# A two-layer vision block on one core: the soft mixture's third layer as hi/lo products, its weights split share by share, and the scan's tables begun three units sooner

## Chip, core and metric

The kernel runs as one program on one core of a Trainium2 chip. The metric is the time of one execution in device microseconds; for the kernel before it is the median of three runs. Engines are named as in the profile: PE (matmuls) with PEld (its weight loads), DVE, ACT, POOL, and SP, which here issues most DMAs.

## What is computed

The reference is a two-layer block on x of shape (4, 256, 32, 32). Layer 0 is a selective scan in four directions over 512 channels with 16 states each, then a soft mixture of eight experts; layer 1 is a two-dimensional cosine transform, then a top-2 mixture of eight experts. The two parts that the change touches are these:

```python
def step(h, inp):                       # scan, L = 1024 tokens, N = 16 states
    x_l, dt_l, B_l, C_l = inp
    da = jnp.exp(dt_l[..., None] * A)
    h = da * h + (dt_l * x_l)[..., None] * B_l[:, :, None, :]
    y = jnp.einsum('bkdn,bkn->bkd', h, C_l)
    return (h, y)

w = jax.nn.softmax(feat @ Wr + br, axis=-1)          # soft mixture, E = 8
h = jnp.einsum('bfd,edh->bfeh', x, W1) + b1
h = jax.nn.relu(_bn(h, g1, be1, m1, v1))
h = jnp.einsum('bfeh,ehk->bfek', h, W2) + b2
h = jax.nn.relu(_bn(h, g2, be2, m2, v2))
y = jnp.einsum('bfeh,ehd->bfed', h, Wo) + bo
return jnp.einsum('bfed,fe->bfd', y, w)
```

## The kernel before

The program is a row of stages, each a block of its own that all engines enter and leave together: front, scan, mix, soft mixture, cosine transform, dispatch, experts, combine.

**Scan** (its stage, lines 430 to 1015). There are 64 groups: 4 images by 4 directions by 4 blocks of 128 channels. A group has 16 units, one for each state n, so there are 1024 units U. Four groups in a row share a direction; call them groups 0 to 3 of a direction. For each unit ACT makes the decay (`decay`, L851), the input comes from PE (a product with a diagonal table, L712) or, for five of the 16 states (`VN`), from POOL (L941), DVE scans (L999), and POOL (L948) or DVE (L1007) multiplies by the C row; PE adds the results up (L736). POOL also makes dt of the next group at unit 5 (`delta`, L925) from what ACT wrote just before: `softplus` at unit 2 (L819, L820), `softplus_exp` at unit 3 (L825), `softplus_ln` at unit 4 (L830). PE's diagonal tables of a direction are 80 small ACT operations (`table_op`, L806, 128x128 each), made anew for each of the 16 directions. From the second on they are handed out over `TAB_SPAN` units, an almost equal number per unit, beginning `TAB_AT` units into group 3 of the direction before: before, from unit 3 of group 3 over 25 units, to unit 11 of group 0 of the direction that uses them. Within unit U, ACT first makes the decay of unit U+2, then the pieces of softplus, then the tables.

**Soft mixture** (`soft_stage`, L1350). Tokens come in 8 chunks of 512, and each chunk goes through the eight experts: 64 steps s. The loop is skewed: in step s PE runs `first(s)`, `second(s-1)` and `third(s-2)`. The first two layers use a split of each fp32 number into hi (rounded to fp32r) and lo (the rest, fp32r): three products hi*hi, hi*lo, lo*hi, so 12 matmuls of 512 columns per layer and step. The third layer has 8 plain fp32 matmuls of 256 columns, each of which stands as two records in the trace (16 per step). ACT writes `relu1` twice (fp32 and hi) and `relu2` once; DVE makes the lo parts (`h1_lo`, L1582) and adds the expert's output into the sum (`add_step`, L1602, four operations). At the last expert of a chunk ACT (`tn_hi`, L1508) and DVE (`tn_lo`, L1573) split the next chunk's input `tns`, for which there is one buffer. The weights of layers 1 and 2 come as 8 loads of 512 KB into two buffers `raw`, are split by ACT (L1512) and DVE (L1577), and Wo comes as one load; PE waits for all of it before its first step (the three waits ahead of `image(0)`). SP then clears 10.5 MB of DRAM (`cleared_d`) with 40 DMAs of 256 KB from a zeroed tile, and stores the chunks.

The order on each engine is written out by hand, in the program's text.

## Time and profile before

| | |
|---|---|
| median of 3 runs | 4780.82 us (4780.71 to 4780.96) |
| the profiled execution | 4783.45 us, of which 4781.6 us are its span |
| busy over the span | PE 4145.8 us (87%), DVE 3584.3 (75%), POOL 3052.5 (64%), ACT 2970.9 (62%) |
| mean granted TensorE clock | 0.944 of full |

The profiled execution lies 2.6 us above the median. The span is that of the slowest core, here the only one; a time in the trace counts from the span's start. The scan takes 276 to 3108 us, the soft mixture 3307 to 3943 us.

### The profile page before, as it was taken

To read this page: it belongs to the slowest core of one execution; us is meant where nothing else is said; L and a number is where in the kernel's file an instruction comes from. 1 tells how busy PE (TensorE), PEld (TensorE's weight loads), DVE (VectorE), ACT (ScalarE), POOL (GpSimd) and SP (SyncE) were. 2 spreads that over 40 slices of the span, in tenths; PEclk is the share of its full clock that TensorE was granted. 3 is DMA by queue.
4 is the path that set the end of the run, shared out by engine and by line. 5 is a ranking of instruction groups with operands and counts; after the bars stand their busy time and mean duration, and the time that the engine had idled before them with its cause. 6 is when DMAs were issued, how large, how long until landed. Compare 5 with 4: busy or idle time off the path is not lost. (4 is left out here: it accounts for less than half of the span.)

```text
span 4781.6 us, 77472 instructions
## 1 busy us (share of the span) xinstructions
PE 4145.8 (87%) x29088; PEld 3649.1 (76%) x29088; DVE 3584.3 (75%) x3228; ACT 2970.9 (62%) x4882; POOL 3052.5 (64%) x1453
## 2 busy tenths in 40 slices
PE   8879989999988988998988998857999996099994
PEld 4468878888878888888888888746888876099994
DVE  5769999999999999999999999932333336177773
ACT  5567677677677677677677677543444444076772
POOL 0059999999999999999999999900000000644445
PEclk9989999999999999999999999976999997599996
DMA  3356676666666666776666676642100001355653
GB/s 115 167 201 233 215 236 231 216 230 231 225 228 228 224 226 225 229 236 222 227 228 222 231 235 212 202 176 90 65 10 5 9 10 37 125 214 207 218 215 112
DMA packets 288160, 857.04 MB, mean 179 GB/s; under 512 B 29290, under 2 KB 108018, under 8 KB 278882
## 3 DMA queue, kind: packets, MB, share of 16 engines
q1 hardware_dynamic: 270178, 747.75, 46.5%
...
## 5 line engine op out<-in xcount | busy, mean ns | idle before, releaser
L948 POOL TENSOR_TENSOR sc_hc<-sc_hst,sc_crow 128x1024 f32<-128x1024 f32 x704 | 1655.6, 2371 | 120.1 <-DVE sc_hst L999 106.3
L999 DVE TENSOR_TENSOR_SCAN sc_hst<-sc_da,sc_ring 128x1024 f32<-128x1024 f32 x704 | 1587.6, 2276 | 99.4 <-ACT sc_ring L851 36.5
L712 PE MATMUL sc_ring<-sc_table,sc_ut 128*128 128x128 f32 x10240 | 1288.7, 281 | 56.1 <-DVE sc_hc L1007 33.2
L712 PEld LDWEIGHTS sc_ring<-sc_table,sc_ut 128*128 128x128 f32 x10240 | 1224.5, 196 | 91.8 <-issue 90.9
L736 PE MATMUL sc_yps<-keep_identity,sc_hc 128*128 128x128 f32 x8192 | 1039.9, 276 | 220.5 <-POOL sc_hc L948 220.5
L736 PEld LDWEIGHTS sc_yps<-keep_identity,sc_hc 128*128 128x128 f32 x8192 | 915.6, 142 | 340.0 <-POOL sc_hc L948 259.2
L851 ACT ACTIVATE sc_da<-sc_dt,sc_nega 128x1024 f32<-128x1024 f32 x704 | 804.7, 1143 | 379.5 <-DVE sc_hst L999 378.6
L941 POOL TENSOR_TENSOR sc_dbx<-sc_dtx,sc_brow 128x1024 f32<-128x1024 f32 x320 | 759.4, 2373 | 260.5 <-DVE sc_dtx L980 260.5
L999 DVE TENSOR_TENSOR_SCAN sc_ring<-sc_ring,sc_dbx 128x1024 f32<-128x1024 f32 x320 | 729.2, 2279 | 48.3 <-POOL sc_dbx L941 44.1
L851 ACT ACTIVATE sc_ring<-sc_dt,sc_nega 128x1024 f32<-128x1024 f32 x320 | 355.7, 1112 | 244.0 <-DVE sc_hst L999 184.8
L1007 DVE TENSOR_TENSOR sc_hc<-sc_ring,sc_crow 128x1024 f32<-128x1024 f32 x320 | 391.9, 1225 | 28.7 <-issue 14.1
L806 ACT ACTIVATE sc_table<-keep_identity,sc_bt 128x128 f32<-128x128 f32 x1280 | 412.3, 392 | 0.0
L1850 POOL MEMSET dc_eps<- 128x1 f32 x1 | 0.1, 98 | 635.1 <-POOLq L1365 635.1
L2225 PE MATMUL mo_up<-mo_xt,mo_w13s 128*128 128x256 f32 (+1 forms) x2640 | 323.5, 283 | 13.3 <-DVE mo_xt L2301 13.3
L2225 PEld LDWEIGHTS mo_up<-mo_xt,mo_w13s 128*128 128x128 f32 (+1 forms) x2640 | 314.5, 188 | 18.6 <-DVE mo_w13s L2296 13.7
L2189 POOL TENSOR_TENSOR mo_w2s<-mo_w,mo_w2s 128x1536 fp32r<-128x1536 f32 x40 | 139.8, 3494 | 223.7 <-ACT mo_w2s L2256 223.7
L1523 ACT ACTIVATE so_h1f<-so_ap,so_bnt,so_bns 128x512 f32<-128x512 f32 x128 | 99.7, 779 | 273.4 <-PE so_ap L1433 263.1
L1602 DVE SCALAR_TENSOR_TENSOR keep_residual<-so_yp,keep_router,keep_residual 128x256 f32<-128x256 f32 (+1 forms) x256 | 111.4, 479 | 170.2 <-PE so_yp L1456 170.2
L1582 DVE TENSOR_TENSOR so_h<-so_h1f,so_h 128x512 fp32r<-128x512 f32 x128 | 88.7, 693 | 199.4 <-ACT so_h L1523 199.4
L1456 PE MATMUL so_yp<-so_wo,so_h 128*128 128x256 f32 x1024 | 231.2, 379 | 0.0
L1433 PE MATMUL so_ap<-so_tns,so_w 128*128 128x512 f32 x768 | 203.6, 415 | 26.8 <-issue 26.8
L2296 DVE TENSOR_TENSOR mo_w13s<-mo_w,mo_w13s 128x462 fp32r<-128x462 f32 x240 | 151.5, 633 | 100.0 <-ACT mo_w13s L2253 100.0
...
## 6 DMA issues: line engine op xcount, KB each, us to landing
sc_crow<-scratch_rows SPq DMA_DIRECT2D x1024, 512.0 KB, 4.9
sc_brow<-scratch_rows SPq DMA_DIRECT2D x80, 512.0 KB, 5.2
sc_src<-scratch_xc SPq DMA_DIRECT2D x64, 512.0 KB, 5.6
scratch_sorted<-so_zero SPq DMA_DIRECT2D x40, 256.0 KB, 5.2
mo_xr<-scratch_sorted SPq DMA_DIRECT2D x40, 256.0 KB, 2.8
scratch_y<-mo_yo SPq DMA_DIRECT2D x40, 256.0 KB
...
```

Source lines behind the costliest of these rows:

```text
L712: mm = pe.matmul(out[:, t * P:(t + 1) * P], ut[:, g % 2, t, :], table[:, r, t, :], start=True, stop=True)
L736: mm = pe.matmul(yps[:, t, :], hc[:, U % HCS, t * P:(t + 1) * P], ident[:], start=(n == 0 and t % 4 == 0), stop=(n == NST - 1), is_transpo ...
L806: op = act.activation(table[:, r, t, :], ident[:], ACT.Identity, scale=bt[:, kq % 2, t, n:n + 1])
L851: act.activation(out, dt[:, g % 2, :], ACT.Exp, scale=nega[:, k, c, n:n + 1]).then_inc(s_da, 1)
L941: pool.tensor_tensor(dbx[:, r % DBXS, :], dtx[:, g % 2, :], brow[:, v, :], ALU.mult).then_inc(s_db, 1)
L948: pool.tensor_tensor(hc[:, U % HCS, :], hst[:, grank(U) % HS, :], crow[:, U % CRING, :], ALU.mult).then_inc(s_hg, 1)
L999: dve.tensor_tensor_scan(ordered(out), ordered(decay), ordered(inputs), 0.0, ALU.mult, ALU.add).then_inc(s_h, 1)
L1007: dve.tensor_tensor(hc[:, U % HCS, :], tile("x", U), crow[:, U % CRING, :], ALU.mult).then_inc(s_hv, 1)
L1433: mm = pe.matmul(out, w12[k12][:, a, e, k, o * P:(o + 1) * P], x[:, b, k, :], start=(n == 0), stop=(n == len(terms) - 1))
L1456: mm = pe.matmul(yp[:, t, :], h2[:, e % 2, k, t * P:(t + 1) * P], wo[:, e, k, :], start=(k == 0), stop=(k == CB - 1))
L2225: mm = pe.matmul(up[0:size, q % BANKS, which, :], w13s[k2][:, a, col:col + size], xt[:, k2, b, c, :], start=(c == 0 and n == 0), stop=(c = ...
L2296: dve.tensor_tensor(w13s[k][:, 1, PIECE[q]], w13[k][:, PIECE[q]], w13s[k][:, 0, PIECE[q]], ALU.subtract).then_inc(s_wlo, 1)
```

## The change

Six things are edited.

1. `TAB_AT` goes from 3 to 0 and `TAB_SPAN` from 25 to 28: the tables begin three units sooner, at unit 0 of group 3, and end at the same unit.
2. The third layer has three fp32r products as the other two: 24 matmuls of 256 columns per step. `relu2` writes its result twice (fp32 into `h2f`, which lies in the part of `tn` that the first chunk no longer needs, and hi), and DVE has a new step `h2_lo`.
3. `h1lo` and `h2lo` have one buffer each; `h1_lo(s)` waits until `second(s-1)` is done, `h2_lo(s)` until `third(s-1)` is.
4. The weights of all three layers come in 24 shares of 256 KB, each loaded into one of two halves of `raw` once the share before the last is split. PE waits for each share where it first uses it; shares 0 to 3 are split ahead of step 0, and three more behind each of the steps 0 to 5, two behind step 6.
5. PE no longer waits for the first bias sum ahead of step 0.
6. The DRAM area is cleared by one DMA from a DRAM tensor of zeros (160 rows of 64 KB), issued behind the last share.

```diff
-    DT_AT, DELTA_AT, PRODUCT_AT, TURN_AT, XP_AT, BT_AT, TAB_AT, TAB_SPAN = 1, 5, 8, 10, (3, 6), 12, 3, 25
+    DT_AT, DELTA_AT, PRODUCT_AT, TURN_AT, XP_AT, BT_AT, TAB_AT, TAB_SPAN = 1, 5, 8, 10, (3, 6), 12, 0, 28
...
+    LAYERS = 3
+    RAWS = 2
+    SHARES = [range(LAYERS * (e + 1) + 1, min(LAYERS * (e + 2) + 1, LAYERS * NE)) for e in range(NE)]
...
-            for n, (k, part) in enumerate(PIECES):
-                if n >= 2:
-                    sp.wait_ge(s_wlo, n - 1)
-                sp.dma_start(raw[:, n % 2], (w1_d, w2_d)[k][:, part]).then_inc(s_raw[n % 2], 16)
-            sp.dma_start(wo[:], wo_d).then_inc(s_wo, 16)
-            sp.wait_ge(s_zero, 1)
-            parts = cleared_d.rearrange("(n p k) c -> n p (k c)", p=P, k=ROWS)
-            for n in range(parts.shape[0]):
-                sp.dma_start(parts[n], zero[:]).then_inc(s_clear, 16)
-            sp.wait_ge(s_clear, 16 * parts.shape[0])
+            for n in range(LAYERS * NE):
+                if n >= RAWS:
+                    sp.wait_ge(s_wlo, n - RAWS + 1)
+                sp.dma_start(raw[:, n % RAWS], (w1_d, w2_d, wo_d)[n % LAYERS][:, n // LAYERS]).then_inc(s_raw[n % RAWS], 16)
+            sp.dma_start(cleared_d, zeros_d).then_inc(s_clear, 16)
+            sp.wait_ge(s_clear, 16)
...
+            def split(i, e, layer):
+                if isinstance(i, int) and i == 0:
+                    pe.wait_ge(s_wlo, LAYERS * e + layer + 1)
...
-            def third(s, e):
-                pe.wait_ge(s_h2, 2 * s + 2 + 2)
+            def third(s, i, e):
+                split(i, e, 2)
+                pe.wait_ge(s_h2lo, 2 * s + 2 + 2)
                 for q in range(2):
                     pe.wait_ge(s_acc, 2 * s + q + 1)
                     for t in (2 * q, 2 * q + 1):
-                        for k in range(CB):
-                            mm = pe.matmul(yp[:, t, :], h2[:, e % 2, k, t * P:(t + 1) * P], wo[:, e, k, :],
-                                           start=(k == 0), stop=(k == CB - 1))
+                        terms = [(k, a, b) for k in range(CB) for a, b in PAIRS]
+                        for n, (k, a, b) in enumerate(terms):
+                            part = h2lo if a else h2[:, e % 2]
+                            mm = pe.matmul(yp[:, t, :], part[:, k, t * P:(t + 1) * P], w[2][:, b, e, k, :],
+                                           start=(n == 0), stop=(n == len(terms) - 1))
                     mm.then_inc(s_py, 1)
...
-            pe.wait_ge(s_acc0, 1)
-            pe.wait_ge(s_wlo, len(PIECES))
-            pe.wait_ge(s_wo, 16)
             image(0)
...
+            def weights_hi(shares):
+                for n in shares:
+                    e, k = divmod(n, LAYERS)
+                    act.wait_ge(s_raw[n % RAWS], 16 * (n // RAWS) + 16)
+                    act.activation(w[k][:, 0, e], raw[:, n % RAWS], ACT.Copy).then_inc(s_whi, 1)
             tn_hi(0)
+            weights_hi(range(LAYERS + 1))
...
                 for o in range(CB):
                     col = e * CB + o
                     act.wait_ge(s_pb, 2 * s + o + 1 + 4)
-                    act.activation(h2[:, e % 2, o, :], bp[:, o, :], ACT.Relu, scale=bns[:, 1, col:col + 1],
-                                   bias=bnt[:, 1, col:col + 1]).then_inc(s_h2, 1)
+                    act.wait_ge(s_h2lo, 2 * s + o + 1)
+                    for out in (h2f[:, o, :], h2[:, e % 2, o, :]):
+                        op = act.activation(out, bp[:, o, :], ACT.Relu, scale=bns[:, 1, col:col + 1],
+                                            bias=bnt[:, 1, col:col + 1])
+                    op.then_inc(s_h2, 1)
...
             def h1_lo(s, e):
+                dve.wait_ge(s_pb, 2 * s + 4)
...
+            def h2_lo(s, e):
+                dve.wait_ge(s_py, 2 * s + 4)
+                for o in range(CB):
+                    dve.wait_ge(s_h2, 2 * s + o + 1 + 2)
+                    dve.tensor_tensor(h2lo[:, o, :], h2f[:, o, :], h2[:, e % 2, o, :], ALU.subtract).then_inc(s_h2lo, 1)
...
                         h1_lo(s, e)
+                        if isinstance(i, int) and i == 0 and e + 1 < NE:
+                            weights_lo(SHARES[e])
                         if e == NE - 1 and not (isinstance(b, int) and b == B - 1 and half == 1):
                             tn_lo(i + 1)
...
+                        if begun or e >= 1:
+                            h2_lo(s - 1, (e - 1) % NE)
```

**ACT in the scan, from unit 0 of group 3 of the first direction.** Rows of the order are line, operation, output and input, size and count; `sc_da` and `sc_ring` at L851 are decays, `sc_yacc` is the drain of the group before, L819 to L830 are softplus. Before:

```order
L851 ACTIVATE sc_ring<-sc_dt,sc_nega 128x1024
L851 ACTIVATE sc_da<-sc_dt,sc_nega 128x1024
L870 ACTIVATE sc_yacc<-sc_yps 128x8x128
L851 ACTIVATE sc_da<-sc_dt,sc_nega 128x1024
L819 ACTIVATE sc_dtx<-sc_ring,sc_bdt 128x1024
L820 ACTIVATE sc_dt<-sc_ring,sc_bdt 128x1024
L860 ACTIVATE sc_su<-sc_ut,sc_bt 128x128
L851 ACTIVATE sc_ring<-sc_dt,sc_nega 128x1024
L825 ACTIVATE sc_dtx<-sc_dtx 128x1024
L860 ACTIVATE sc_su<-sc_ut,sc_bt 128x128
L806 ACTIVATE sc_table<-keep_identity,sc_bt 128x128 x3
L851 ACTIVATE sc_da<-sc_dt,sc_nega 128x1024
```

Now:

```order
L806 ACTIVATE sc_table<-keep_identity,sc_bt 128x128 x2
L851 ACTIVATE sc_da<-sc_dt,sc_nega 128x1024
L870 ACTIVATE sc_yacc<-sc_yps 128x8x128
L806 ACTIVATE sc_table<-keep_identity,sc_bt 128x128 x3
L851 ACTIVATE sc_da<-sc_dt,sc_nega 128x1024
L819 ACTIVATE sc_dtx<-sc_ring,sc_bdt 128x1024
L820 ACTIVATE sc_dt<-sc_ring,sc_bdt 128x1024
L860 ACTIVATE sc_su<-sc_ut,sc_bt 128x128
L806 ACTIVATE sc_table<-keep_identity,sc_bt 128x128 x3
L851 ACTIVATE sc_ring<-sc_dt,sc_nega 128x1024
L825 ACTIVATE sc_dtx<-sc_dtx 128x1024
L860 ACTIVATE sc_su<-sc_ut,sc_bt 128x128
```

Behind the decays of units 0, 1 and 2 stand two, three and three tables, where none stood; `softplus_ln` (L830) comes after eleven tables instead of three.

**ACT at the start of the soft mixture.** `so_tns` is the split of the first chunk, `so_w` a piece of the weights, `so_h1f` and `so_h` at L1523 are `relu1`. Before:

```order
L1508 ACTIVATE so_tns<-keep_normed 128x1024
L1512 ACTIVATE so_w<-so_raw 128x1024 x8
L1523 ACTIVATE so_h1f<-so_ap,so_bnt,so_bns 128x512
L1523 ACTIVATE so_h<-so_ap,so_bnt,so_bns 128x512
L1523 ACTIVATE so_h1f<-so_ap,so_bnt,so_bns 128x512
L1523 ACTIVATE so_h<-so_ap,so_bnt,so_bns 128x512
```

Now, from the set of shares behind step 0 on (L1515 splits a share, L1529 is `relu1`, L1540 is `relu2`, whose fp32 output `h2f` lies in `keep_normed`):

```order
L1515 ACTIVATE so_w<-so_raw 128x512 x3
L1529 ACTIVATE so_h1f<-so_ap,so_bnt,so_bns 128x512
L1529 ACTIVATE so_h<-so_ap,so_bnt,so_bns 128x512
L1529 ACTIVATE so_h1f<-so_ap,so_bnt,so_bns 128x512
L1529 ACTIVATE so_h<-so_ap,so_bnt,so_bns 128x512
L1540 ACTIVATE keep_normed<-so_bp,so_bnt,so_bns 128x512
L1540 ACTIVATE so_h<-so_bp,so_bnt,so_bns 128x512
L1540 ACTIVATE keep_normed<-so_bp,so_bnt,so_bns 128x512
L1540 ACTIVATE so_h<-so_bp,so_bnt,so_bns 128x512
L1515 ACTIVATE so_w<-so_raw 128x512 x3
```

All weights were split ahead of step 0; now three shares stand behind the relus of each of the first steps.

**DVE in the soft mixture's first steps.** L1590 splits a share, L1599 is `h1_lo`, L1605 `h2_lo`, L1624 `add_step`. Now:

```order
L1599 TENSOR_TENSOR so_h1lo<-so_h1f,so_h 128x512 x2
L1590 TENSOR_TENSOR so_w<-so_raw,so_w 128x512 x3
L1605 TENSOR_TENSOR so_h2lo<-keep_normed,so_h 128x512 x2
L1599 TENSOR_TENSOR so_h1lo<-so_h1f,so_h 128x512 x2
L1590 TENSOR_TENSOR so_w<-so_raw,so_w 128x512 x3
L1624 SCALAR_TENSOR_TENSOR keep_residual<-so_yp,keep_router,keep_residual 128x256 x4
L1605 TENSOR_TENSOR so_h2lo<-keep_normed,so_h 128x512 x2
```

`add_step` and `h2_lo` stand behind the three shares of their step; before, all of the weights' splits stood ahead of the first `h1_lo`.

## Rows read from the trace of the kernel before

**Rows 1.** Windows: length, busy us (x) of PE, PEld, DVE, ACT, POOL; clock, DMA share, GB/s.
```profile
276.00:3108.00 2832.00, 2557.10 (x20357) 2323.01 (x20356) 2661.81 (x1344) 2013.51 (x3198) 2679.41 (x1149) 0.98 0.67 224
3307.00:3340.00 33.00, 3.78 (x8) 2.50 (x8) 13.05 (x15) 11.06 (x12) 0.56 (x2) 0.50 0.61 206
3340.00:3943.00 603.00, 598.83 (x2616) 495.29 (x2616) 216.06 (x398) 283.78 (x391) 0.00 (x0) 0.99 0.07 24
```

**Rows 2.** Timeline of the soft mixture's start: start, length, instruction, idle before.
```profile
3308.31 22.15 SPq L1411 DMA_DIRECT2D so_raw<-W_in  x8
...
3309.59 3.78 PE L1483 MATMUL so_tp<-so_bo,keep_router_turned 8*128 8x256 f32 x8 [3.58 <-DMA so_bo<-bo_in]
...
3311.00 1.22 DVE L1573 TENSOR_TENSOR so_tns<-keep_normed,so_tns 128x1024 fp32r<-128x1024 f32 x1
...
3340.14 5.46 PE L1433 MATMUL so_ap<-so_tns,so_w 128*128 128x512 f32 x12 [26.76 <-issue]
```

**Rows 3.** DMA issues: KB each and median us from issue to landing.
```profile
mo_xr<-scratch_sorted SPq DMA_DIRECT2D x40, 256.0 KB, 2.8
...
so_raw<-W_in SPq DMA_DIRECT2D x8, 512.0 KB, 4.2
```

**Rows 4.** Timeline of one step of the soft mixture, PE and ACT.
```profile
3416.97 3.16 PE L1433 MATMUL so_ap<-so_tns,so_w 128*128 128x512 f32 x12
...
3418.85 0.78 ACT L1523 ACTIVATE so_h1f<-so_ap,so_bnt,so_bns 128x512 f32<-128x512 f32 x1 [4.16 <-PE so_ap L1433]
...
3421.65 0.78 ACT L1532 ACTIVATE so_h<-so_bp,so_bnt,so_bns 128x512 f32<-128x512 f32 x1
...
3422.78 3.62 PE L1456 MATMUL so_yp<-so_wo,so_h 128*128 128x256 f32 x16
...
3426.05 3.16 PE L1433 MATMUL so_ap<-so_tns,so_w 128*128 128x512 f32 x12
```

**Rows 5.** Groups of the page: busy us, mean ns, idle before.
```profile
L1602 DVE SCALAR_TENSOR_TENSOR keep_residual<-so_yp,keep_router,keep_residual 128x256 f32<-128x256 f32 (+1 forms) x256 | 111.4, 479 | 170.2 <-PE so_yp L1456 170.2
L1582 DVE TENSOR_TENSOR so_h<-so_h1f,so_h 128x512 fp32r<-128x512 f32 x128 | 88.7, 693 | 199.4 <-ACT so_h L1523 199.4
```

**Rows 6.** Groups by form in the expert stage, 4300 to 4420 us.
```profile
L2237 PE MATMUL mo_yp<-mo_w2s,mo_hid 128*128 128x256 f32 x299 | 37.0, 282 | 0.0
...
L2237 PEld LDWEIGHTS mo_yp<-mo_w2s,mo_hid 128*128 128x128 f32 x297 | 35.1, 189 | 0.0
...
L2261 ACT ACTIVATE mo_xt<-mo_tp 128x512 fp32r<-128x512 f32 x10 | 5.7, 574 | 0.0
```

**Rows 7.** Timeline from the first chunk's last step into the second chunk.
```profile
3405.52 1.04 ACT L1508 ACTIVATE so_tns<-keep_normed 128x1024 fp32r<-128x1024 f32 x1
3406.59 1.23 DVE L1573 TENSOR_TENSOR so_tns<-keep_normed,so_tns 128x1024 fp32r<-128x1024 f32 x1 [2.29 <-ACT so_tns L1508]
...
3407.90 3.16 PE L1433 MATMUL so_ap<-so_tns,so_w 128*128 128x512 f32 x12
```

**Rows 8.** Timeline of the soft mixture's end.
```profile
3928.90 3.16 PE L1433 MATMUL so_bp<-so_h,so_w 128*128 128x512 f32 x12
...
3939.00 0.88 DVE L1602 SCALAR_TENSOR_TENSOR keep_residual<-so_yp,keep_router,keep_residual 128x256 f32<-128x256 f32 x2 [0.85 <-PE so_yp L1456]
```

**Rows 9.** Waits of POOL, 400 to 3180 us: us in total, times, longest.
```profile
POOL sc_dt L925 <- ACT sc_dtx L830: 29.6, 30, 1.7
```

**Rows 10.** Timeline of ACT in a group 3 of the scan.
```profile
957.62 1.12 ACT L851 ACTIVATE sc_ring<-sc_dt,sc_nega 128x1024 f32<-128x1024 f32 x1 [0.23 <-DVE sc_hst L999]
...
959.92 0.97 ACT L806 ACTIVATE sc_table<-keep_identity,sc_bt 128x128 f32<-128x128 f32 x3
960.80 1.14 ACT L851 ACTIVATE sc_da<-sc_dt,sc_nega 128x1024 f32<-128x1024 f32 x1
```

**Rows 11.** Windows of the scan around a wait of PE.
```profile
789.80:793.20 3.40, 1.34 (x12) 1.15 (x11) 3.37 (x3) 3.40 (x10) 3.40 (x3) 0.99 0.13 52
793.20:796.60 3.40, 3.40 (x18) 3.40 (x17) 3.20 (x2) 3.40 (x8) 3.40 (x2) 0.50 0.82 245
```

More of the change, by code:

```diff
@@ L1373, in sem @@
             return ctx.enter_context(nc.semaphore("so_" + name))
[L1375 to L1377 removed]
+        raw = sb("raw", [P, RAWS, CB, C])
+        w = [sb(f"w{k + 1}", [P, 2, NE, CB, C], F32R) for k in range(LAYERS)]
         bn = sb("bn", [P, 2, 5, NE * CB])
@@ L1382, in soft_stage @@
         eps = sb("eps", [P, 1])
-        ROWS = 2
-        zero = sb("zero", [P, ROWS * C])
         tns = sb("tns", [P, 2, CB, TK], F32R)
         h1f = sb("h1f", [P, CB, TK])
-        h1 = sb("h1", [P, 2, 2, CB, TK], F32R)
-        h2 = sb("h2", [P, 2, CB, TK])
+        h1 = sb("h1", [P, 2, CB, TK], F32R)
+        h1lo = sb("h1lo", [P, CB, TK], F32R)
+        h2 = sb("h2", [P, 2, CB, TK], F32R)
+        h2lo = sb("h2lo", [P, CB, TK], F32R)
+        h2f = tn[:, :, 0:TK]
         ap = ps("ap", [P, CB, TK])
@@ L1394, in soft_stage @@
         s_pass = sem("passed_on")
-        s_zero, s_clear = sem("zero"), sem("cleared")
-        s_raw = [sem(f"raw{k}") for k in range(2)]
-        s_wo, s_whi, s_wlo, s_thi, s_tlo, s_h1lo = [sem(n) for n in ("wo_in", "w_hi", "w_lo", "tn_hi", "tn_lo", "h1_lo")]
+        s_clear = sem("cleared")
+        s_raw = [sem(f"raw{k}") for k in range(RAWS)]
+        s_whi, s_wlo, s_thi, s_tlo, s_h1lo, s_h2lo = [sem(n) for n in ("w_hi", "w_lo", "tn_hi", "tn_lo", "h1_lo", "h2_lo")]
         s_w, s_eps, s_bn, s_sd = sem("weights_in"), sem("eps"), sem("bn_step"), sem("bn_dev")
@@ L1441, in first, with second @@
                     pe.wait_ge(s_h1, 2 * s + o + 1)
-                    product(ap[:, o, :], 0, e, o, tns).then_inc(s_pa, 1)
-            def second(s, e):
+                    product(ap[:, o, :], 0, e, o, tns[:, 0], tns[:, 1]).then_inc(s_pa, 1)
+            def second(s, i, e):
+                split(i, e, 1)
                 pe.wait_ge(s_h1lo, 2 * s + 2 + 2)
@@ L1493, in _ @@
             s_end = CHUNKS * NE
-            second(s_end - 1, NE - 1)
-            third(s_end - 2, NE - 2)
-            third(s_end - 1, NE - 1)
+            second(s_end - 1, CHUNKS - 1, NE - 1)
+            third(s_end - 2, CHUNKS - 1, NE - 2)
+            third(s_end - 1, CHUNKS - 1, NE - 1)
         @block.scalar
@@ L1521, in relu1 @@
                     act.sem_inc(s_pass, 1)
-                    for out in (h1f[:, o, :], h1[:, e % 2, 0, o, :]):
+                    for out in (h1f[:, o, :], h1[:, e % 2, o, :]):
                         op = act.activation(out, ap[:, o, :], ACT.Relu, scale=bns[:, 0, col:col + 1],
@@ L1626, in _ @@
             image(B - 1)
-            for e in (NE - 2, NE - 1):
-                add_step((CHUNKS - 1) * NE + e, CHUNKS - 1, 1, e)
+            add_step(CHUNKS * NE - 2, CHUNKS - 1, 1, NE - 2)
+            h2_lo(CHUNKS * NE - 1, NE - 1)
+            add_step(CHUNKS * NE - 1, CHUNKS - 1, 1, NE - 1)
 def dct_stage(nc, dctw_d, dcth_d, x2_d, rw_d, lower_d, ident, x1, tokens, gates, ranks):
```

41 lines of the change are left out of this document (20 added, 21 removed).

## The prediction, made before the changed kernel ran

> **What bounds the kernel now.** I looked first at the windows by stage [rows 1]. In the scan POOL is busy 2679 of 2832 us and DVE 2662, and PE and ACT less. There the tables (ACT) can matter only where POOL or DVE waits for ACT. At the soft mixture's start PE works 3.8 of 33 us, and in its loop 599 of 603 at full clock: the start is bound by the weights' arrival, the loop by PE alone. The timeline of the start [rows 2] shows PE idle from 3313.4 to 3340.1, while eight loads are issued over 22 us and split. The timeline of one step [rows 4] gives the loop's pitch: 3426.05 - 3416.97 = 9.08 us, of which `first` and `second` take 5.81 and the third layer's 16 records 3.27. ACT starts `relu1` 1.88 us into the step and four relus later, at 4.68, `relu2`, so a relu costs 0.70.
>
> **The third layer.** The 8 fp32 matmuls become 24 fp32r matmuls of 256 columns with weights of 128 columns, which is the form of the expert stage's second product: 37.0 us for 299 [rows 6], 0.124 each. 24 of them take 2.97 us, 0.29 less than now. ACT then has 8 relus, 5.6 us, and DVE four subtractions of 0.69 and four additions, together 4.5 us [rows 5], both under PE's 8.8. The single buffer of h1lo makes DVE wait for `second(s-1)`, which ends 5.8 us into the step; `h1_lo` is done at 7.4 and PE wants it at 11.8. `h2_lo` runs after `add_step` and is done 4 us ahead of its product. So within a chunk the step falls by 0.29: 50 of the 56 steps of chunks 1 to 7, **-14.5 us**.
>
> **The chunk's end.** Here the longer `relu2` stands ahead of `tn_hi` on ACT, behind which DVE's `tn_lo` and PE's next `first` are queued. Now `tn_lo` ends at 3406.59 + 1.23 = 3407.82 and PE starts at 3407.90 [rows 7]: there is no slack left. With the change ACT has eight relus from 1.88 to 7.4, `tn_hi` (1.04) to 8.5, `tn_lo` (1.23) to 9.8, where PE would be free at 8.8. The step costs 9.8 in place of 9.08. Six such steps lie between chunks 1 and 7: **+4.3 us**. A cheaper third layer gives nothing there.
>
> **The start.** A share is 256 KB. The nearest load of that size lands in 2.8 us, the 512 KB pieces in 4.2 [rows 3]; I take 2.8, since the size is the same. Share 0 lands at 3311.1, ACT's copy (0.57) [rows 6] is hidden, and DVE splits it (0.69) behind `tn_lo` [rows 2] by 3312.9. PE's bias products end at 3313.4, then `first(0)` starts, 26.7 us sooner. But the shares are then in the way. A set of three costs more than its 1.7 us on ACT and 2.1 on DVE: its third load may be issued only when its first share is split, so copy, subtraction, load, copy and subtraction follow each other: 0.57 + 0.69 + 2.8 + 0.57 + 0.69, with signalling 5.4 us, in which ACT and DVE stand still for the load. Count from W, the end of a set on DVE. ACT was free 0.7 before; `relu1` ends at W + 2.1. DVE does `add_step` (1.8) and `h2_lo`, whose first half ends at W + 2.5; `relu2` waits for that since h2lo and h2f are single, and ends at 5.3. The next set ends at W + 10.7 (10.3 in steps 1 and 2, which have no `add_step`). PE has 8.8 us of work per step, so the sets bound chunk 0. The first set: shares 2 and 3 are split at 3317.0 and 3317.7, `relu1(0)` ends at 3320.5, share 4 is split at 3321.9, share 6 at 3326.0. Five more sets end at 3326.0 + 2 x 10.3 + 3 x 10.7 = 3378.7. Step 6 has two shares, both loaded by then. From there `add_step` and `h2_lo` 3.2, `third(4)` 3.0, and the last step with its chunk's end 9.8: chunk 1 begins at 3394.7 in place of 3407.9 [rows 7]. The 26.7 us gained at the front leave **-13.2 us**.
>
> **The end.** Now the last additions end 3939.88 - 3928.90 = 11.0 us after `second(63)` starts [rows 8]. With the change `third(63)` waits for `h2_lo(63)`, which stands behind `add_step(62)` on DVE: 3.0 (`second`) + 2.97 + 0.2 + 0.9 + 1.4 + 2.97 + 0.2 + 0.9 = 12.6. **+1.6 us**. The pair of plain products ran without that wait.
>
> **The clear.** 10.5 MB in one DMA behind the last share, from about 3380. At the 224 GB/s of the scan [rows 1] it takes 47 us, and only the chunk stores wait for it. It could set the end only below 20 GB/s. Nothing. PE's dropped wait for the first bias sum is in the start's count.
>
> **The tables.** POOL waits for ACT's `softplus_ln` 30 times, 29.6 us, longest 1.7 [rows 9]: about 1.6 in each of 15 groups 0 and 0.4 in each of 15 groups 3. A table costs ACT 0.88 / 3 = 0.29 us [rows 10]. In group 0 one table fewer stands between the last wait for DVE and the logarithm: -0.29. In group 3 the tables behind units 0 and 1 fall into idle time of ACT, but the three behind unit 2 delay the decay at 957.62 (0.88 less its 0.3 of idle time and slack): +0.55 for POOL [rows 10]. From unit 7 on the lower rate has made this up. POOL is the busiest engine, so both count: 15 x (0.55 - 0.29) = **+3.9 us**. Bounds: -4.4, if group 3 absorbs the delay, and +8.3, if group 0 gains nothing.
>
> **Sum:** -14.5 + 4.3 - 13.2 + 1.6 + 3.9 = -17.9 us. The profiled execution took 4783.45 us, 2.6 above the median of the runs; applied to that median of 4780.8 it gives **4763 us**. Own range of this case: 4 us either way for the third layer (a tenth of a microsecond per step), -8 to +4 for the tables, and up to +11 if shares land in 4.2: 4751 to 4780.
>
> **Rivals.**
>
> *Landing, not work, sets the start.* If a share takes the 4.2 us of the larger piece [rows 3], each of eight loads in the chain costs 1.4 more, and 11 of the 13 us are given back: 4774. For it: a DMA's time is mostly not its bytes. Against: the 256 KB row.
>
> *The clock falls in chunk 0* (the other side). Each step there has 1.9 us in which PE waits for a share or for `h2_lo`. In the scan PE waited 2.1 us, working 1.34 of 3.4, and the next stretch ran at 0.50, the 1.2 GHz level [rows 11]. `first(0)` at that level took 5.46 us for 12 matmuls [rows 2] in place of 3.0, so a cold step is some 16.6 us against the set's 10.6: +6 us per step, +42 over seven, 4805. It decides from about four cold steps; with one short cold stretch per step the idle time swallows it. Against it: a cold PE is busy without a gap, and after 3340 it went back to full clock on such work [rows 1, 2]. The Trainium skill warns of this very pattern ("TensorE: Matmul & The Clock Gate", section "HAM oscillation"): waits for the next operands between bursts throttle the clock again in every turn. By that rule the time would be the 4805 above; the falling clock after a wait in the scan agrees with it, the short gap speaks for less.
>
> *The weight loads bound the third layer.* A load lasts 0.189 us [rows 6]. If each product waited for its own, 24 x 0.189 = 4.54 in place of 3.27: 56 x 1.57 more than forecast, 4851. The Trainium skill's rule in the same page ("Weight-path perf modes") turns the fast weight load off for fp32 inputs; by that rule this would be the case if fp32r counts as fp32. Against it stands the pitch of 0.124 with loads of 0.189 beside it [rows 6]: they overlap.
>
> *The tables relieve more.* If the start in group 3 is free and the wait in group 0 goes altogether, 24 us are saved there in place of 3.9 lost: 4735. Against: only one table of sixteen leaves group 0's critical stretch.
>
> *It doesn't do what it says.* If PE in effect still waited long for the shares (sets slower than thought), the start gives nothing: 4776; that is within the first rival.
>
> **Chances.** Forecast 0.61, landing 0.15, clock 0.12 (a part of it below 4790), weight loads 0.03, tables 0.05, others 0.04. A measurement of this kernel can tell about 0.2% (9.6 us) from no change, so faster means below 4771.3. Of the forecast case 0.55 lies there, with the tables 0.60 and a little of the rest: faster 0.62; same 0.24 (the landing case and the forecast's upper end); slower 0.14. The range that leaves 2 in 10 out is 4750 to 4786.
>
> **What would show it.** Right: third layer's blocks of 24 matmuls in about 3.0 us and a step pitch of 8.8; PE idle about 0.7 to 1.1 us ahead of each chunk, waiting for `tn_lo`; `first(0)` near 3313 and chunk 1 near 3395, with ACT idle 2 us per step on a share's DMA; about 12.6 us from `second(63)` to the end; POOL's waits for `softplus_ln` 1.3 in group 0 and 0.9 in group 3. The forecast would be wrong if the granted clock in chunk 0 is far below 1, if the third layer's pitch is not near 0.124 per product, or if the scan's length changes by over 9 us.

## The result, and the profile after

The changed kernel takes **4744.56 us** (median of 4 runs, 4741.33 to 4752.9) against 4780.82 before: 0.9928 of it, with a 95% interval of 0.9916 to 0.994. That is 36 us less. The forecast was 4763, with a range from 4750: the sign was right, and the time fell by twice what I had summed up. The profiled execution took 4744.02 us, 4742.2 of them its span, at a mean clock of 0.942.

A table of stages says where to look. Each is taken from its first instruction to that of the next stage.

| | before | after | difference |
|---|---|---|---|
| front, scan, mix (to the soft mixture's first instruction) | 3307.5 | 3305.2 | -2.3 |
| soft mixture | 635.7 | 600.7 | -35.0 |
| all behind it | 838.4 | 836.3 | -2.1 |

Nothing was changed behind the soft mixture, so its 2.1 us show what two executions differ by. The gain is in the soft mixture.

The first view of it is the windows: length, busy us (x) of PE, PEld, DVE, ACT, POOL, clock, DMA share, GB/s.

```profile
276.00:3108.00 2832.00, 2567.79 (x20351) 2334.40 (x20350) 2661.63 (x1343) 2011.71 (x3191) 2680.73 (x1149) 0.98 0.67 224
...
3312.00:3391.80 79.80, 68.94 (x331) 57.14 (x329) 43.24 (x74) 54.37 (x83) 0.00 (x0) 0.91 0.40 136
3391.80:3905.90 514.10, 501.68 (x2796) 433.46 (x2796) 257.10 (x476) 320.41 (x458) 0.00 (x1) 0.99 0.06 19
```

The scan reads as before [rows 1]. The 33 us start with PE busy for 3.8 is gone; chunk 0 has PE busy 69 of 80 us at a clock of 0.91, and the chunks behind it PE busy nearly throughout.

The start, in the timeline of PE and ACT (start, length, instruction, count, idle before and its releaser):

```profile
3307.28 3.78 PE L1487 MATMUL so_tp<-so_bo,keep_router_turned 8*128 8x256 f32 x8 [3.60 <-DMA so_bo<-bo_in]
3310.99 8.80 PE L1427 MATMUL so_ap<-so_tns,so_w 128*128 128x512 f32 x24
...
3334.74 0.77 PE L1460 MATMUL so_yp<-so_w,so_h 128*128 128x256 f32 x2 [4.66 <-issue]
```

```profile
3317.96 1.21 ACT L1515 ACTIVATE so_w<-so_raw 128x512 fp32r<-128x512 f32 x2
3322.12 0.63 ACT L1515 ACTIVATE so_w<-so_raw 128x512 fp32r<-128x512 f32 x1 [2.95 <-DMA so_raw<-W_in]
3322.66 0.76 ACT L1529 ACTIVATE so_h1f<-so_ap,so_bnt,so_bns 128x512 f32<-128x512 f32 x1
...
3327.95 1.19 ACT L1515 ACTIVATE so_w<-so_raw 128x512 fp32r<-128x512 f32 x2
3332.09 0.63 ACT L1515 ACTIVATE so_w<-so_raw 128x512 fp32r<-128x512 f32 x1 [2.95 <-DMA so_raw<-W_in]
...
3337.92 1.18 ACT L1515 ACTIVATE so_w<-so_raw 128x512 fp32r<-128x512 f32 x2
```

PE's first product starts at 3310.99, and it runs on without the 26.76 us of [rows 2]. A set of three splits begins on ACT at 3317.96, 3327.95 and 3337.92, 10.0 us apart; the later ones follow 10.6, 10.5, 11.9 and 10.5 us apart. In each of the full sets ACT stands still 2.95 to 3.08 us for the third share's load, with its Relus behind it. The profile's DMA issues answer to [rows 3]: the shares land in the 2.8 us taken.

```profile
so_raw<-W_in SPq DMA_DIRECT2D x16, 256.0 KB, 2.8
...
so_raw<-Wo_in SPq DMA_DIRECT2D x8, 256.0 KB, 2.8
...
scratch_sorted<-zeros_in SPq DMA_DIRECT2D x1, 35.1
```

The timeline of PE at the end of chunk 0 and in the steps behind it answers to [rows 4, 7]:

```profile
3391.81 3.08 PE L1427 MATMUL so_ap<-so_tns,so_w 128*128 128x512 f32 x12 [0.91 <-DVE so_tns L1584]
...
3400.41 2.97 PE L1427 MATMUL so_ap<-so_tns,so_w 128*128 128x512 f32 x12
3403.21 0.40 PE L1427 MATMUL so_bp<-so_h,so_w 128*128 128x512 f32 x1
...
3408.89 2.97 PE L1427 MATMUL so_ap<-so_tns,so_w 128*128 128x512 f32 x12
...
3417.39 2.96 PE L1427 MATMUL so_ap<-so_tns,so_w 128*128 128x512 f32 x12
```

A step takes 8.48 to 8.50 us (the starts at 3400.41, 3408.89 and 3417.39), where the forecast had 8.79. `first` takes 2.80 of it (3400.41 to 3403.21), not the 3.00 of before. PE's wait for `tn_lo` ahead of chunk 1 is 0.91 us, and 0.88 to 1.07 at the seven chunk ends.

Of POOL's waits one row answers to [rows 9], and the timeline of ACT in the same group 3 to [rows 10]:

```profile
POOL sc_dt L925 <- ACT sc_dtx L830: 33.7, 30, 1.4
```

```profile
955.05 0.98 ACT L806 ACTIVATE sc_table<-keep_identity,sc_bt 128x128 f32<-128x128 f32 x3
955.93 1.10 ACT L851 ACTIVATE sc_ring<-sc_dt,sc_nega 128x1024 f32<-128x1024 f32 x1
...
958.21 0.98 ACT L806 ACTIVATE sc_table<-keep_identity,sc_bt 128x128 f32<-128x128 f32 x3
959.09 1.14 ACT L851 ACTIVATE sc_da<-sc_dt,sc_nega 128x1024 f32<-128x1024 f32 x1
960.13 1.05 ACT L830 ACTIVATE sc_dtx<-sc_dtx 128x1024 f32<-128x1024 f32 x1
```

POOL waits 33.7 us in place of 29.6: three tables now stand ahead of both decays that come before the logarithm (L830). Its wait in a group 0 went from 1.66 to 1.37 us and that in a group 3 from 0.37 to 0.90, where the forecast had 1.3 and 0.9.

In the soft mixture three moments cut the stage up: its first instruction, the start of chunk 1, the start of `second(63)`. Before they are 3307.5, 3407.9 and 3928.9, and the next stage begins at 3943.2; after they are 3305.2, 3391.8, 3890.5 and 3905.9:

```profile
3890.52 0.39 PE L1427 MATMUL so_bp<-so_h,so_w 128*128 128x512 f32 x1
```

So the start went from 100.4 to 86.6 us (-13.8), the loop from 521.0 to 498.7 (-22.3), the end from 14.3 to 15.4 (+1.1). The forecast had -13.2, -10.2 and +1.6. **It failed in the loop.**

### The profile page after: what moved, and what is told of

Same layout as the page of the kernel before. It is cut to its first block and busy times, and to the rows that moved or that the text cites. A ratio compares the mean times of both kernels' runs of the same rounds, so it can differ in the third digit from the quotient of the medians.

```text
span 4742.2 us, 78962 instructions
## 1 busy us (share of the span) xinstructions
PE 4129.4 (87%) x29600; PEld 3656.7 (77%) x29600; DVE 3660.5 (77%) x3372; ACT 3055.2 (64%) x5026; POOL 3051.8 (64%) x1452
## 5 line engine op out<-in xcount | busy, mean ns | idle before, releaser
L851 ACT ACTIVATE sc_da<-sc_dt,sc_nega 128x1024 f32<-128x1024 f32 x704 | 805.1, 1144 | 385.7 <-DVE sc_hst L999 384.6
L999 DVE TENSOR_TENSOR_SCAN sc_ring<-sc_ring,sc_dbx 128x1024 f32<-128x1024 f32 x320 | 729.4, 2279 | 43.0 <-POOL sc_dbx L941 38.1
L851 ACT ACTIVATE sc_ring<-sc_dt,sc_nega 128x1024 f32<-128x1024 f32 x320 | 355.6, 1111 | 232.4 <-DVE sc_hst L999 173.2
L1007 DVE TENSOR_TENSOR sc_hc<-sc_ring,sc_crow 128x1024 f32<-128x1024 f32 x320 | 391.8, 1224 | 27.1 <-issue 10.7
L2251 PEld LDWEIGHTS mo_up<-mo_xt,mo_w13s 128*128 128x128 f32 (+1 forms) x2640 | 314.0, 187 | 17.2 <-DVE mo_w13s L2322 12.2
L1599 DVE TENSOR_TENSOR so_h1lo<-so_h1f,so_h 128x512 fp32r<-128x512 f32 x128 | 83.0, 688 | 216.4 <-PE so_bp L1427 214.2
L1529 ACT ACTIVATE so_h1f<-so_ap,so_bnt,so_bns 128x512 f32<-128x512 f32 x128 | 99.6, 778 | 184.5 <-PE so_ap L1427 173.5
L2346 DVE TENSOR_TENSOR mo_hidf<-mo_act,mo_up 128x256 f32<-128x256 f32 x240 | 101.1, 421 | 142.9 <-ACT mo_act L2300 130.2
L860 ACT ACTIVATE sc_su<-sc_ut,sc_bt 128x128 f32<-128x128 f32 x512 | 200.4, 391 | 0.0
```

The lines of the kernel that those rows point to most:

```text
L851: act.activation(out, dt[:, g % 2, :], ACT.Exp, scale=nega[:, k, c, n:n + 1]).then_inc(s_da, 1)
L860: op = act.activation(su[:, s, t, :], ut[:, g % 2, t, :], ACT.Identity, scale=bt[:, g // DB % 2, t, n:n + 1])
L999: dve.tensor_tensor_scan(ordered(out), ordered(decay), ordered(inputs), 0.0, ALU.mult, ALU.add).then_inc(s_h, 1)
L1007: dve.tensor_tensor(hc[:, U % HCS, :], tile("x", U), crow[:, U % CRING, :], ALU.mult).then_inc(s_hv, 1)
L2251: mm = pe.matmul(up[0:size, q % BANKS, which, :], w13s[k2][:, a, col:col + size], xt[:, k2, b, c, :], start=(c == 0 and n == 0), stop=(c = ...
```

## The experiments

Ratios are to the kernel before on the same chip, with a 95% interval; stage lengths are those of the profiled execution.

### The tables alone, and the tables back

```diff
-... TAB_AT, TAB_SPAN = 1, 5, 8, 10, (3, 6), 12, 3, 25      (kernel before)
+... TAB_AT, TAB_SPAN = 1, 5, 8, 10, (3, 6), 12, 0, 28
```

> The kernel before with only the tables' two numbers changed (0 and 28). Theory A, that the two waits of POOL for softplus_ln change by -0.29 and +0.45 us in 15 groups each and that both count: +2.4 to +3.9 us, 4783 to 4785, the waits 1.3 us in group 0 and 0.82 us in group 3. Theory B, that the part of the whole change's gain that lies outside the soft mixture (4 us of the span) comes from the tables: -3 to -5 us, 4776 to 4778, with the scan shorter by that much. Theory C: the delay in group 3 is absorbed and the time stays within 1 us.

Measured: 4784.34 us (11 runs), ratio 1.0011, interval 1.0002 to 1.0020, so +4.4 us on that chip, where before has 4779.93 (+1 to +10 us by the interval).

> The changed kernel with the tables' numbers put back (3 and 25), everything else changed. Theory A (tables cost a little): 1 to 4 us faster than the changed kernel, 4741 to 4743. Theory B (tables give the 4 us outside the soft mixture): 4748 to 4749. The front and the expert stage, which were 1.3 and 2 us shorter in the profile after, should keep that if another edit causes it.

Measured: 4743.70 us (5 runs), ratio 0.9928 (0.9914 to 0.9941), the ratio of the changed kernel itself. POOL's wait for `softplus_ln` is 30.0 us in the one and 32.6 in the other:

```profile
POOL sc_dt L925 <- ACT sc_dtx L830: 32.6, 30, 1.4
```

```profile
POOL sc_dt L925 <- ACT sc_dtx L830: 30.0, 30, 1.7
```

The first is of the tables alone, the second of the tables back. The waits move as forecast, and the time of the tables alone by a step near the forecast's +3.9. In the other pair no such step is seen: the ratio is the same, where one Theory had the time 1 to 4 us lower and the other 4 us higher. The starts in all profiles of this study point the same way as far as they can: the soft mixture begins at 3302.3 to 3307.5 us (mean 3305.3) in the four with 3/25, and at 3305.2 to 3314.6 (mean 3308.5) in the ten with 0/28. So the tables' part of the change probably costs some 3 to 4 us; executions differ by more than that ahead of the soft mixture alone, and only the run of the tables alone is clear of them.

### The third layer ahead of the second

```diff
+                        if begun or e >= 2:
+                            third(s - 2, (e - 2) % NE)
                         if begun or e >= 1:
                             second(s - 1, (e - 1) % NE)
-                        if begun or e >= 2:
-                            third(s - 2, (e - 2) % NE)
```

> The kernel before with third(s-2) ahead of second(s-1) in PE's order. In the trace of before the first layer's block, which follows the plain fp32 block, takes 3.00 us and the second layer's 2.81 for the same 12 matmuls; after the change both take 2.81. Theory A, that a block of fp32r products costs 0.19 us more behind plain fp32 matmuls: now the second layer's block takes 3.00 and the first layer's 2.81, the step stays at 9.07. The rival, that the 0.19 us belong to the first layer (its weights or its operand tns): the first layer's block stays at 3.00 wherever it stands.

Measured: 4820.39 us, the profiled execution being the only one. The timeline of PE:

```profile
3409.72 4.56 PE L1433 MATMUL so_ap<-so_tns,so_w 128*128 128x512 f32 x12 [3.07 <-DVE so_tns L1573]
3414.07 3.70 PE L1456 MATMUL so_yp<-so_wo,so_h 128*128 128x256 f32 x16
3417.43 3.17 PE L1433 MATMUL so_bp<-so_h,so_w 128*128 128x512 f32 x12
3420.43 2.96 PE L1433 MATMUL so_ap<-so_tns,so_w 128*128 128x512 f32 x12
3423.23 2.97 PE L1456 MATMUL so_yp<-so_wo,so_h 128*128 128x256 f32 x13
```

Behind the plain fp32 block it is now `second` that takes 3.00 us (3417.43 to 3420.43), and `first`, no longer behind it, takes 2.80. So the 0.19 us belong to the block that follows the plain fp32 one, whichever it is. Why it is slower there no run shows.

Within a chunk the step stays at 9.07 us, as expected. That the order itself would cost some 40 us stood in neither Theory; 37 of them are in the stage (672.3 us against 635.7), by the waits at the chunk ends and the clock behind them: `relu2` comes later, and `tn_hi` and `tn_lo` with it, so PE stands still 3.07 to 3.27 us there. The windows of the same kernel show what the clock does about it:

```profile
3406.60:3409.70 3.10, 0.04 (x1) 0.00 (x0) 1.26 (x2) 1.72 (x2) 0.00 (x0) 1.00 0.00 0
3410.80:3414.20 3.40, 3.40 (x10) 2.62 (x9) 1.12 (x3) 1.45 (x2) 0.00 (x0) 0.50 0.00 0
```

A wait of 3.1 us, and the granted clock falls to 0.50 (1.2 GHz) behind it: the 12 products of `first` take 4.35 us there (3409.72 to 3414.07) and 2.80 in the next step (3420.43 to 3423.23).

### The third layer back to fp32, with all else of the change kept

```diff
-                        terms = [(k, a, b) for k in range(CB) for a, b in PAIRS]
-                        for n, (k, a, b) in enumerate(terms):
-...
+                        for k in range(CB):
+                            mm = pe.matmul(yp[:, t, :], h2[:, e % 2, k, t * P:(t + 1) * P].bitcast(F32),
+                                           w[2][:, 0, e, k, :].bitcast(F32), start=(k == 0), stop=(k == CB - 1))
```

> The changed kernel with all its loads, splits and buffers, but the third layer again as 8 plain fp32 products per unit, of the high parts alone: it leaves out the low parts of h2 and of the third weights. Theory A (PE's own price: a product of two split parts takes 0.1196 us and a plain fp32 product 0.4075 us, and the first layer's block costs 0.19 us more behind a plain fp32 block): third block 3.26 us, first block 3.00, pitch of a dense step 9.07 against 8.49 us. Over 48 such steps +28 us, less where chunk ends hide it (PE waits there for tn_lo about 1 us less per chunk, up to 6 us back): +22 to +28 us, near 4768. Theory B (the 0.29 us per step that my sum did not have came from the changed order of loads, splits and buffers, not from the third layer's products): pitch near 8.78, first block 2.81, about +14 us or less.

Measured: 4776.08 us (10 runs), ratio 0.9989 (0.998 to 0.9999), 0.6% above the changed kernel's ratio. The timeline of PE:

```profile
3425.62 3.16 PE L1427 MATMUL so_ap<-so_tns,so_w 128*128 128x512 f32 x12
3428.62 0.40 PE L1427 MATMUL so_bp<-so_h,so_w 128*128 128x512 f32 x1
...
3431.43 3.62 PE L1458 MATMUL so_yp<-so_w,so_h 128*128 128x256 f32 x16
3434.69 1.52 PE L1427 MATMUL so_ap<-so_tns,so_w 128*128 128x512 f32 x5
```

`first` 3.00, `second` 2.81, third layer 3.26, pitch 9.07: each number of before is back, and the stage takes 627.7 us, 27.0 more than after. Loads, splits and buffers are those of the change, and so is the start, 86.2 us. So PE's own price of the third layer is what the loop gained: 0.58 us per step, Theory A.

### The splits all ahead of the loop, with the third layer of the change kept

```diff
-    SHARES = [range(LAYERS * (e + 1) + 1, min(LAYERS * (e + 2) + 1, LAYERS * NE)) for e in range(NE)]
+    SHARES = [range(0) for e in range(NE)]
-            weights_hi(range(LAYERS + 1))
+            weights_hi(range(LAYERS * NE))
-            weights_lo(range(LAYERS + 1))
+            weights_lo(range(LAYERS * NE))
```

> The changed kernel with all 24 shares split ahead of the first step, none in between. Theory A: a share then costs about 2.1 us (a load of 2.8, a copy of 0.6 and a subtraction of 0.7, over two buffers), the first matmul starts some 52 us after the stage's begin in place of 5.7, and chunk 0 takes 70 us in place of 81: about +36 us, 4780, with the step's pitch in the loop at 8.49 as in the changed kernel. The rival, that the interleaved splitting itself makes the loop's steps shorter or longer in later chunks, would show another pitch than 8.49 in chunks 1 to 7.

Measured: 4778.64 us (10 runs), ratio 0.9997 (0.9987 to 1.0006). The time came out as expected, the way there not: the first matmul was to start 52 us into the stage. In the timeline PE runs `first(0)` 5.8 us into it, as it waits for one share alone, and then waits 42.70 us for the first Relu, which stands behind 24 splits on ACT:

```profile
3314.09 5.49 PE L1427 MATMUL so_ap<-so_tns,so_w 128*128 128x512 f32 x12
3362.28 5.43 PE L1427 MATMUL so_ap<-so_tns,so_w 128*128 128x512 f32 x12 [42.70 <-ACT so_h L1529]
```

Chunk 1 begins 117.6 us after the stage's first instruction in place of 86.6, while the pitch within a chunk stays at 8.47 to 8.50. The two gains are thus apart: the order of the splits is worth 31 us here, at the start only, and the loop's pitch does not depend on it. It is worth more than the 13.8 us against the kernel before. That one had the weights of two layers to split ahead, 16 shares' worth, and this has 24: its start is 17.2 us longer, 2.15 us for each share more, near the 2.1 expected of a share.

### The gate input split sooner, and the shares in two parts

Two edits take away what the profile after shows as the next waits. The first puts `tn_hi` ahead of `relu2` on ACT and `tn_lo` ahead of `h1_lo` on DVE:

```diff
+                        if e == NE - 1 and not (isinstance(b, int) and b == B - 1 and half == 1):
+                            tn_hi(i + 1)
                         if not isinstance(b, int) or b > 0 or half > 0 or e >= 1:
                             relu2(s - 1, (e - 1) % NE)
-...
```

> The changed kernel with the next chunk's gate input split sooner: tn_hi ahead of the last unit's second Relu on ACT and tn_lo ahead of h1_lo on DVE. Theory A (PE's idle 0.88 to 1.07 us at each of seven chunk ends is the wait for tn_lo, which stands behind the Relu and h1_lo): the seven waits go or fall under 0.3 us, and second(s-1) is not held, since the Relu is needed later: 5 to 7 us less, near 4738. Theory B (the engines are loaded so that what is moved up makes the Relu late by as much): PE waits instead for h2 or h2_lo at the same steps by 0.7 us, and the time is the same within 2 us.

> The same program as the one with the gate input's split sooner, again, as the control of the spread bias products on this chip: Theory A of the falls: they begin again only at the end of the bias products, in 3 to 7 of the 7 chunks (5 before). Theory B: in another number, none to seven, or elsewhere in the step. Time 4738 to 4742.

Measured: 4740.27 us (4 runs), ratio 0.9911 (0.9896 to 0.9926), and for the same program on another chip 4741.67 (5 runs), ratio 0.9916 (0.9902 to 0.9929). The seven waits are gone in both profiles, and steps at a chunk's end take 8.47 to 8.50 us. But in the first of them the stage takes 597.0 us and in the second 589.8. Against a profile of the changed kernel that, like the second, has no fall of the clock in the loop (597.6 us, below), the edit gives 7.8 us. Theory A of the waits holds. Of the falls the first profile has five in the loop, the second none: Theory A of the control missed.

The second edit splits one share behind the first Relu and two behind the second (here on ACT; `weights_lo` on DVE alike):

```diff
                         relu1(s, e)
+                        if isinstance(i, int) and i == 0 and e + 1 < NE:
+                            weights_hi(SHARES[e][:1])
                         if not isinstance(b, int) or b > 0 or half > 0 or e >= 1:
                             relu2(s - 1, (e - 1) % NE)
                         if isinstance(i, int) and i == 0 and e + 1 < NE:
-                            weights_hi(SHARES[e])
+                            weights_hi(SHARES[e][1:])
```

> The changed kernel with chunk 0's splits placed in two parts: one share behind the first Relu, two behind the second, so that no split stands in front of work of the current unit while its own load is on the way. Theory A (the period of 10.0 us per set in chunk 0 is the landing of 2.6 to 3.1 us plus the splits in series on ACT, with the Relus behind them): steps of chunk 0 near 8.5 to 9 us, PE's clock not at half there, 8 to 12 us less, near 4734. Theory B (the period is set by the two raw buffers' turn-round, whatever stands between them): steps of chunk 0 stay at 10 us, time the same within 2 us.

Measured: 4740.26 us (5 runs), ratio 0.9917 (0.9903 to 0.993), where 4734 was expected. Chunk 1 begins 77.4 us into the stage in place of 86.6. The timeline of ACT shows why: from the second set on, the shares are there.

```profile
3323.62 0.63 ACT L1515 ACTIVATE so_w<-so_raw 128x512 fp32r<-128x512 f32 x1 [2.86 <-DMA so_raw<-W_in]
...
3330.90 0.64 ACT L1515 ACTIVATE so_w<-so_raw 128x512 fp32r<-128x512 f32 x1 [0.25 <-DMA so_raw<-W_in]
...
3338.37 0.63 ACT L1515 ACTIVATE so_w<-so_raw 128x512 fp32r<-128x512 f32 x1 [0.38 <-DMA so_raw<-W_in]
```

The sets follow each other in some 7.4 us. So the 10.0 us of a set came from the place of the waits, not from the two buffers. PE's longest wait in chunk 0, once its first product has started, is now 1.03 us, and the clock does not fall behind it.

> Both edits together (gate input split sooner at the chunk ends, splits of chunk 0 in two parts). If each edit works on its own place, the gains add: the sum of the two alone, 13 to 19 us less than the changed kernel, near 4728. If the splits' second part stands in front of the gate input's split at the end of chunk 0, the sum falls short by about 1 to 3 us there.

Measured: 4730.51 us (4 runs), ratio 0.9891 (0.9876 to 0.9907), stage 579.2 us, chunk 1 at 74.7. Both gains are there. With the tables' numbers of before as well:

> Both edits of chunk 0 and the chunk ends, and the tables' 3/25 as before. If the tables' part costs in this kernel what it cost in the kernel before (+4.4 us there), it gives 2 to 5 us less than with 0/28: near 4727, and DVE's softplus work waits 1.58 and 0.29 us on POOL in groups 0 and 3 again. If that cost is within what executions of the scan differ by, 4730 within 2 us.

Measured: **4725.28 us** (4 runs, 4720.25 to 4729.17), ratio 0.9884 (0.9869 to 0.9899), the fastest of the study, 1.2% less than before. The expectation's words on DVE mean POOL's waits for ACT: they are 1.67 and 0.36 us, as before. Against the kernel with both edits and 0/28 the intervals overlap, so the tables' share of it is not shown by this pair.

### A second profile of the change, and the clock in the loop

> The changed kernel itself on this chip, for a second profile of it: pitch of a dense step 8.49, PE's idle of 0.9 to 1.1 us at seven chunk ends, the soft stage 600 us long; falls of the clock in the dense loop, if any, at the end of the bias products. What its scan, its front end and its moment stage differ by from the first profile is the measure of what executions differ by outside the change: 1 to 3 us. Time 4742 to 4748.

Measured: 4750.31 us (5 runs, 4743.57 to 4753.58), ratio 0.9937 (0.9923 to 0.995). Its profiled execution spends 597.6 us in the soft mixture: start 85.2, loop 495.6, end 16.8. It is the fastest of its five executions. The loop is 3.1 us shorter than in the first profile, since in that one the clock fell twice in it. Here are windows of the first profile around one of the falls:

```profile
3503.60:3507.60 4.00, 4.00 (x27) 3.36 (x25) 3.38 (x8) 0.78 (x2) 0.00 (x0) 1.00 0.00 0
3507.90:3511.30 3.40, 3.40 (x9) 2.68 (x9) 0.00 (x0) 0.84 (x2) 0.00 (x0) 0.50 0.00 0
3511.30:3514.70 3.40, 3.40 (x16) 2.69 (x16) 0.00 (x0) 2.94 (x5) 0.00 (x0) 1.00 0.00 0
```

and the timeline of PE there:

```profile
3505.70 1.99 PE L1468 MATMUL so_tp<-so_bo,keep_router_turned 8*128 8x256 f32 x8
3507.62 4.61 PE L1427 MATMUL so_ap<-so_tns,so_w 128*128 128x512 f32 x12
```

PE had not waited. What ran ahead of the fall were the bias products of the next chunk, 8 rows deep, and the same holds for every fall of the other profiles that no wait stands ahead of: two here, two with the tables back, two with the splits all ahead, five with the gate input sooner, two with the shares in two parts. All thirteen begin 0.1 to 0.6 us behind the end of such a block. Eleven lie in the loop; two are in chunk 0, at 3398.3 with the splits all ahead and at 3356.2 with the shares in two parts. In the four profiles with a plain fp32 third layer none stands behind such a block. So I spread these products over four steps:

```diff
-                        if e == 4 and not (isinstance(b, int) and b == B - 1 and half == 1):
-                            bias_sums(i + 1, 1 - half)
+                        if 1 <= e <= NB and not (isinstance(b, int) and b == B - 1 and half == 1):
+                            bias_sums(i + 1, 1 - half, e - 1)
```

> The kernel with the gate input's split sooner, and the four bias products (8 rows deep) of the next chunk issued one behind each of the steps of units 1 to 4 and not together behind unit 4's step. Theory A (the clock falls to 0.5 because PE has 1.99 us of these 8-row products in one piece: all falls in the dense loop began at their end): no fall in the dense loop, 5 x 1.65 us = 8 us less than in the profile with them, near 4732 in the profiled execution. Theory B (the falls come from the chip at large, such as its power, and only happen to land there): falls go on, one in some chunks, at other places of the step; time 4740.

Measured: 4746.99 us (5 runs), ratio 0.993 (0.9916 to 0.9943), 5 us **above** its control on the same chip (4741.67), not 8 below. The loop has no fall, but the control's profile has none either, so it tells nothing of the cause. What it does show is the price of spreading: the four steps take 9.2 to 9.3 us in place of 8.48, and with the 8.59 of the step behind them that is 3.3 more, where the block in one piece lengthens its step and the next by 2.1 together. Its loop is 6.9 us longer than the control's (494.5 against 487.6), six chunks of such steps. So this block of plain fp32 products costs more when it is cut up. The cause of the falls in the loop stays open; they come in some executions of the same program and not in others, 1.55 us each.

## Why the prediction was right in sign and wrong in size

The terms against two profiles of the changed kernel:

| term | forecast | first profile | second profile |
|---|---|---|---|
| the step within a chunk | -14.5 | -28.2 | -28.2 |
| the chunk's end | +4.3 | +2.8 | +2.8 |
| falls of the clock in the loop | 0 | +3.1 | 0 |
| the start | -13.2 | -13.8 | -15.2 |
| the end | +1.6 | +1.1 | +2.5 |
| soft mixture | -21.8 | -35.0 | -38.1 |
| all else, the tables among it | +3.9 | -4.4 | -1.7 |

Start and end are cut at the moments named above; the chunk ends are the six steps of 9.52 to 9.72 us in place of 9.07 to 9.24; a fall is 10.13 in place of 8.58; the first line is what is left of the loop. The two profiled executions lie 39.4 us apart where 17.9 were summed up. Of the 21.5 us between, 13.7 are the step's and 8.3 stand under all else, where nothing but the tables was changed; the other rows cancel. So the step is what failed, and that the median fell out of the range at 4750 is in part what executions differ by.

**The third layer** is the step that failed: "24 of them take 2.97 us, 0.29 less than now". The mechanism was right, and its size was half of the true one, by two errors of the same sign.

- *The pitch of a product.* 0.124 us was busy time over count, 37.0 for 299 [rows 6]. The group's blocks of 30 products go at two paces by turns: 3.59 us from start to start of the next block for the one at 4312.36 and 3.71 for the one at 4325.09, 0.120 and 0.124 each. Why every other one is slower is not shown. The rest of the excess is that the busy time of a block runs 0.07 us past the start of what follows, since the last product keeps its full 0.28 us. The timeline of the kernel before had the pitch in blocks of 66 products too, 60 of them of the same shape and 6 with 106 columns of weights:

```profile
4316.83 8.07 PE L2225 MATMUL mo_up<-mo_xt,mo_w13s 128*128 128x256 f32 x66
4324.74 0.60 PE L2211 MATMUL mo_tp<-keep_identity,mo_xr 128*128 128x128 f32 x4
```

(4324.74 - 4316.83) / 66 is 0.1198 to the start of the next block. The third layer's 24 took 2.87 us, 0.1196 each. That is 0.10 us per step.

- *The neighbour.* I read `first` and `second` as 5.81 together and let both be. They are 12 products of one form each, but 3.00 and 2.81: 3416.97, 3419.97 and 3422.78 are their starts in [rows 4]'s step. The difference was a cost of the fp32 block ahead of `first`, and it goes with that block. That is 0.19 us per step. The order turned about and the third layer back to fp32 show it from both sides.

Together 0.29 us, over 49 steps 14 us: the miss of the first line to within a microsecond. The range of "a tenth of a microsecond per step" was drawn around the pitch alone and had no term for what the block does to its neighbours.

**The chunk's end.** As forecast the wait turns up at `tn_lo`, behind four more Relus; 9.5 to 9.7 us where 9.8 was forecast. One such step in the timeline:

```profile
3453.45 2.97 PE L1427 MATMUL so_ap<-so_tns,so_w 128*128 128x512 f32 x12
...
3455.13 0.78 ACT L1529 ACTIVATE so_h1f<-so_ap,so_bnt,so_bns 128x512 f32<-128x512 f32 x1 [2.90 <-PE so_ap L1427]
...
3460.61 1.05 ACT L1509 ACTIVATE so_tns<-keep_normed 128x1024 fp32r<-128x1024 f32 x1
...
3461.70 1.22 DVE L1584 TENSOR_TENSOR so_tns<-keep_normed,so_tns 128x1024 fp32r<-128x1024 f32 x1 [1.13 <-ACT so_tns L1509]
...
3463.06 3.07 PE L1427 MATMUL so_ap<-so_tns,so_w 128*128 128x512 f32 x12 [0.95 <-DVE so_tns L1584]
```

The first Relu starts 1.68 us into the step and not 1.88, since `first` no longer stands behind a plain fp32 block, and the eight take 5.48 us where 5.6 was taken.

**The start** was right in its terms: 2.8 us per load, ACT idle 2.95 to 3.08 for the third share of each set, sets 10.0 us apart against the 10.3 taken and then 10.5 to 10.6, with one of 11.9, against 10.7. **The end** too: `third(63)` waits 2.17 us for `h2_lo(63)`, and the last additions end 12.0 us after `second(63)` starts in the first profile and 13.4 in the second, where 12.6 was forecast; in the second the clock is at 0.50 from 3893.9, around that wait. **The clear** took 35.1 us behind the last share and nothing waited for it.

**The tables** were right in mechanism, and their alone measured +4.4 against +3.9. The comparison of single profiles hides that: in both profiles all else came out shorter, by 4.4 and 1.7 us.

**The rivals.** Landing of 4.2 us: the row has 2.8. The weight loads: they last 0.188 us and overlap, at a pitch of 0.1196. The tables' relief: the run of the tables alone excludes it. *The clock* came in part:

```profile
3323.00:3330.00 7.00, 5.77 (x24) 4.44 (x24) 3.16 (x5) 6.14 (x10) 0.00 (x0) 1.00 0.12 37
3330.00:3334.70 4.70, 0.09 (x1) 0.00 (x0) 1.95 (x4) 2.61 (x5) 0.00 (x0) 0.91 0.34 117
3334.70:3340.00 5.30, 5.25 (x24) 5.29 (x25) 2.53 (x4) 4.40 (x8) 0.00 (x0) 0.50 0.14 48
```

Behind a wait of 4.66 us PE works at 0.50 for 5.9 us, and the sets on ACT keep their pace across it. The clock fell once more in chunk 0, from 3357.7 to 3361.1, behind a wait of 1.78 us, and not in each step. That second fall was not hidden: its step takes 14.01 us, and 12.48 in the second profile, which has no fall there. It accounts for the 1.4 us between the two starts of the table. The Trainium skill ("TensorE: Matmul & The Clock Gate", section "HAM oscillation") has the clock throttled again in every turn of a loop that waits for operands between bursts. That held in the order turned about, where each wait of some 3.1 us was followed by half the clock. In chunk 0 of the change it did not happen in every turn: half the clock followed the wait of 4.66 us in both profiles, and the waits of 1.55 to 1.84 us in the other steps once, in the first profile.
